# Row 0's q and k projected between the last expert's two stages, x^T of two rows on chip, last gates stored from ScalarE's queue

## The diff under test

- `project_z` of row 0's first half moves from behind the last expert's down stage to between its gate-and-up stage and its down stage. Its banks of `w` are 3 and 0 in place of 0 and 1. `round_z` moves ahead of the last gates' activation on ScalarE.
- The last expert's four gate stores are issued by ScalarE's queue, each behind its activation, and no longer by SyncE's queue ahead of `store_z`.
- `xs_hi` and `xs_lo` hold two rows, with a semaphore for each; row 1's loads stand behind the first two stacks. The load of x and of the gates of row 0 moves behind the stacks of groups 2 and 3.
- `z1` in DRAM becomes (2, 2, 128, 3, T): the three copies lie beside each other for each channel; `store_z` then writes a plain slice, and the stacks hold their 48 rows in the order (d, r).

```diff
 def store_z(sp, c, io, n):
...
-            dst = io.z1[n % 2, s].rearrange("h (r d) t -> h r d t", d=D1)[:, r]
-            sp.dma_start(dst, c.zt[:, part, s, :].bitcast(F32)).then_inc(c.z_stored, 16)
+            sp.dma_start(io.z1[n % 2, s, :, r], c.zt[:, part, s, :].bitcast(F32)).then_inc(c.z_stored, 16)
...
 # experts
+        def store(queue, e, i):
+            queue.wait_ge(g_done, NT * e + i + 1)
+            dst = io.gate1.rearrange("b (e k) c -> e b k c", e=E1)[bass.ds(e, 1), 2 * i:2 * i + 2]
+            queue.dma_start(dst.rearrange("o b k c -> (o b) k c"), go[:, i, :]).then_inc(g_stored, 16)
 # SyncE
-                store(E1 - 2)
-                store(E1 - 1)
+                for i in range(NT):
+                    store(sp, E1 - 2, i)
                 store_z(sp, c, io, 0)
 # ScalarE, ffn
+                    if last:
+                        act.wait_ge(a_bias_done, 1)
+                        for s in range(2):
+                            round_z(act, c, 0, s, w[:, 3 - 3 * s, :])
                     for i in range(NT):
...
                         act.activation(go[:, i, :], dn[:, i, 0:C], ACT.Silu).then_inc(g_done, 1)
+                        if last:
+                            store(act, e, i)
...
-                act.wait_ge(a_bias_done, 1)
-                for s in range(2):
-                    round_z(act, c, 0, s, w[:, s, :])
 # VectorE
-                    rest_z(dve, c, 0, s, w[:, s, :])
+                    rest_z(dve, c, 0, s, w[:, 3 - 3 * s, :])
 # TensorE, ffn, between the two stages
+                    if last:
+                        pe.wait_ge(a_hi_done, 2)
+                        pe.wait_ge(a_lo_done, 2)
+                        for s, ready in enumerate(((hid_done, NF1 * e + 4), (silu_done, NF1 * e + 5))):
+                            pe.wait_ge(ready[0], ready[1])
+                            project_z(pe, c, 0, s, w[:, 3 - 3 * s, :], (c.xt1_hi[:, :, 0:T], c.xt1_lo[:, :, 0:T]))
...
-                pe.wait_ge(a_hi_done, 2)
-                pe.wait_ge(a_lo_done, 2)
-                for s in range(2):
-                    project_z(pe, c, 0, s, w[:, s, :], (c.xt1_hi[:, :, 0:T], c.xt1_lo[:, :, 0:T]))
 # attention1
-        xs_hi, xs_lo = (t.sb(n, [P, NC, T], F32R) for n in ("xs_hi", "xs_lo"))
+        xs_hi, xs_lo = (t.sb(n, [P, 2, NC, T], F32R) for n in ("xs_hi", "xs_lo"))
...
-                    zq, zk = (io.z1[n % 2, s, g % 2 * HG:(g % 2 + 1) * HG].rearrange("(a e) r t -> e r a t", e=2) for s in range(2))
+                    heads = slice(g % 2 * HG * D1, (g % 2 + 1) * HG * D1)
+                    zq, zk = (io.z1[n % 2, s, heads].rearrange("(a e d) r t -> e (d r) a t", e=2, d=D1) for s in range(2))
...
                 load_stacks(0)
                 load_xs(0)
                 load_stacks(1)
-                sp.wait_ge(c.g_stored, 16 * NT * E1)
-                load_xg(0)
+                load_xs(1)
                 store_half(0, 1)
                 load_stacks(2)
                 load_stacks(3)
-                sp.wait_ge(vp_done, NT)
-                load_xs(1)
+                sp.wait_ge(c.g_stored, 16 * NT * E1)
+                load_xg(0)
```

More of the change, by code:

```diff
@@ L985, in load @@
                     load2(e)
[L987 to L992, removed]
                 for b in range(B):
@@ L1008, in _ @@
                     load(e + 2)
-                    store(e)
+                    for i in range(NT):
+                        store(sp, e, i)
                 sp.wait_ge(hi13, 2 * E1)
@@ L1200, in tokens, with ffn @@
                     return xt[:, k, :].rearrange("p (b e k) -> p b e k", b=B, e=E1)[:, :, bass.ds(e, 1), :].rearrange("p b o k -> p b (o k)")
-                def ffn(e, u):
+                def ffn(e, u, last=False):
                     pe.wait_ge(hi13, 2 * e + 2)
@@ L1251, in _ @@
                 for e in range(E1):
-                    ffn(e, e % 2)
-                pe.wait_ge(a_hi_done, 2)
-                pe.wait_ge(a_lo_done, 2)
-                for s in range(2):
-                    project_z(pe, c, 0, s, w[:, s, :], (c.xt1_hi[:, :, 0:T], c.xt1_lo[:, :, 0:T]))
+                    ffn(e, e % 2, last=e == E1 - 1)
 def attention1(nc, c, io):
@@ L1296, in attention1 @@
         sn_hi_done = t.sem("a_sn_hi_done")
-        xs_in = t.sem("a_xs_in")
+        xs_in = [t.sem(f"a_xs_in{r}") for r in range(2)]
         xg_in = t.sem("a_xg_in")
@@ L1340, in load_xs @@
                 def load_xs(b):
-                    sp.dma_start(xs_hi[:].bitcast(F32), io.xt1_hi[:, :, bass.ds(b * T, T)]).then_inc(xs_in, 16)
-                    sp.dma_start(xs_lo[:].bitcast(F32), io.xt1_lo[:, :, bass.ds(b * T, T)]).then_inc(xs_in, 16)
+                    sp.dma_start(xs_hi[:, b % 2].bitcast(F32), io.xt1_hi[:, :, bass.ds(b * T, T)]).then_inc(xs_in[b % 2], 16)
+                    sp.dma_start(xs_lo[:, b % 2].bitcast(F32), io.xt1_lo[:, :, bass.ds(b * T, T)]).then_inc(xs_in[b % 2], 16)
                 def load_xg(b):
@@ L1427, in project_half @@
                     if s == 0:
-                        pe.wait_ge(xs_in, 32 * b + 32)
+                        pe.wait_ge(xs_in[b % 2], 32 * (b // 2) + 32)
                     if b == 0:
@@ L1438, in project_half @@
                         pe.wait_ge(so_done, NT * (b - 3) + NT // 2 + s + 1)
-                    project_z(pe, c, 2 * b + u, s, bank, (xs_hi, xs_lo))
+                    project_z(pe, c, 2 * b + u, s, bank, (xs_hi[:, b % 2], xs_lo[:, b % 2]))
                 def project_v(b, i):
@@ L1446, in project_v @@
                     else:
-                        pe.wait_ge(xs_in, 32)
+                        pe.wait_ge(xs_in[0], 32)
                     for k in range(NC):
-                        xh, xl = (a[:, k, i * P:(i + 1) * P] for a in (xs_hi, xs_lo))
+                        xh, xl = (a[:, b % 2, k, i * P:(i + 1) * P] for a in (xs_hi, xs_lo))
                         pe.matmul(w[:, i % 2, 0:C], xh, wq_hi[:, k, 2 * C:], start=(k == 0), stop=False)
@@ L1803 @@
     io.xt1_lo = nc.dram_tensor("xt1_lo_scratch", (P, NC, B * T), F32, kind="Internal").ap()
-    io.z1 = nc.dram_tensor("z1_scratch", (2, 2, H1 // 2, S3, T), F32, kind="Internal").ap()
+    io.z1 = nc.dram_tensor("z1_scratch", (2, 2, P, 3, T), F32, kind="Internal").ap()
     io.out = nc.dram_tensor("out_dram", (B, T, C), F32, kind="ExternalOutput").ap()
```

## The program it belongs to

```python
B, T, C = 8, 512, 256            # rows, tokens, channels; 16 heads of 16 in the second attention; 8 experts
xn = layernorm(x)
# attention
q, k, v = (heads(xn @ w.T + b) for w, b in ((wq, bq), (wk, bk), (wv, bv)))
s = merge(softmax(q @ k.T / sqrt(16)) @ v) @ wo.T + bo
# experts: expert e sees tokens 64 e .. 64 e + 63 of every row
gate, up = einsum('becd,edf->becf', xn, w1), einsum('becd,edf->becf', xn, w3)     # d 256, f 704
g = silu(einsum('becf,efd->becd', silu(gate) * up, w2))
return x + s * g
```

## Where the time went without the edit

| what | us |
|---|---|
| device time, median of 3 runs (lowest, highest) | 2011.26 (2010.79, 2012.76) |
| the profiled execution's own time | 2010.16 |
| its span in the profile | 2008.4 |
| TensorE matmuls busy, of the span | 1849.8 (92%) |
| VectorE busy, of the span | 1411.8 (70%) |
| ScalarE busy, of the span | 1191.0 (59%) |
| last matmul of the experts' block, start | 1381.80 |
| first score of the second attention, start | 1406.38 |

### One profiled run, no edit

One profiled execution on the slowest core, in us unless ns is written; L12 is line 12 of the kernel. 1 busy time (PEld: TensorE's weight loads), 2 busy tenths in 40 slices (PEclk: granted clock), 3 DMA queues, 4 the chain that ended last, 5 costly groups with the idle time before them and its releaser, 6 DMA issues. The chain is left out here.

```text
span 2008.4 us, 32448 instructions
## 1 busy us (share of the span) xinstructions
PE 1849.8 (92%) x11568; PEld 1413.1 (70%) x11568; DVE 1411.8 (70%) x2881; ACT 1191.0 (59%) x2809; POOL 605.5 (30%) x958
## 2 busy tenths in 40 slices
PE   1999999999999999999999969995699999999997
PEld 1888888878878878888788758884455555555554
DVE  5785885885877858868858764442577777777773
ACT  3675674674665756756747655543366666665664
POOL 0354453452543543534435423222000110011012
PEclk9999999999999999999999989998699999999998
DMA  6111211111111111111101166332543544453421
GB/s 231 43 38 27 53 39 37 37 39 42 33 33 43 43 33 43 43 29 46 43 22 43 33 231 236 117 125 72 152 117 92 150 123 114 136 147 104 125 78 42
DMA packets 103279, 162.34 MB, mean 81 GB/s; under 512 B 11216, under 2 KB 52688, under 8 KB 102608
## 3 DMA queue, kind: packets, MB, share of 16 engines
q1 hardware_dynamic: 103120, 160.27, 28.6%
HBM read 80.55 MB, written 46.14 MB: 63 GB/s over the span
## 5 line engine op out<-in xcount | busy, mean ns | idle before, releaser
L1581 DVE TENSOR_REDUCE nm<-ps 128x1 f32<-128x512 f32 x512 | 338.4, 687 | 136.1 <-PE ps L1460 133.5
L1674 ACT ACTIVATE pt<-pst 128x512 f32<-128x512 f32 x512 | 290.3, 599 | 208.3 <-PE pst L1469 205.8
L805 POOL TENSOR_SCALAR pr<-pr,rinv 128x128 f32<-128x128 f32 (+3 forms) x512 | 263.2, 533 | 375.5 <-DVE rinv L693 375.5
L573 ACT ACTIVATE pr<-sc,nmax 128x128 f32<-128x128 f32 (+3 forms) x512 | 268.1, 527 | 143.4 <-DVE nmax L682 141.9
L682 DVE TENSOR_REDUCE nmax<-sc 128x1 f32<-128x128 f32 (+3 forms) x512 | 223.3, 485 | 77.2 <-PE sc L409 77.1
L1460 PE MATMUL ps<-kb,qb 96*128 96x512 f32 x512 | 237.0, 465 | 36.1 <-DMA kb<-z_scratch 24.2
L811 POOL TENSOR_TENSOR qk<-ra,rb 128x256 f32<-128x256 f32 x256 | 182.9, 735 | 206.7 <-DVE rb L704 171.1
L1460 PEld LDWEIGHTS ps<-kb,qb 96*128 96x128 f32 x512 | 97.7, 191 | 194.4 <-DVE nm L1581 123.3
L1469 PE MATMUL pst<-qb,kb 128*128 128x512 f32 x512 | 206.8, 406 | 3.6 <-ACT pt L1674 3.2
L421 PE MATMUL w<-ident,pr 128*128 128x128 f32 x1280 | 171.6, 281 | 25.7 <-DVE rb L704 19.7
L1416 POOL TENSOR_TENSOR so<-so,g_sb 128x256 f32<-128x256 f32 x32 | 23.5, 733 | 551.8 <-DVE so L1618 551.8
(11 more groups left out here) (213 smaller groups left out, 4229.5 us busy)
## 6 DMA issues: line engine op xcount, KB each, us to landing
k<-k SPq DMA_DIRECT2D x256, 128.0 KB, 2.2
z_scratch<-zt SPq DMA_DIRECT2D x96, 256.0 KB
qb<-z_scratch SPq DMA_DIRECT2D x64, 192.0 KB, 3.9
kb<-z_scratch SPq DMA_DIRECT2D x64, 192.0 KB, 4.1
raw<-in_w SPq DMA_DIRECT2D x16, 640.0 KB, 6.1
raw<-in_w SPq DMA_DIRECT2D x8, 704.0 KB, 4.3
xa<-in_x SPq DMA_DIRECT2D x2, 2048.0 KB, 13.8
x<-in_x SPq DMA_DIRECT2D x8, 512.0 KB, 4.0
```

Source lines behind the costliest of these rows:

```text
L573: act.activation(pr[:, h, SOFF[i]:SOFF[i] + (i + 1) * P], sc[:, bank, at:at + (i + 1) * P], ACT.Exp, bias=nmax[:, h, i:i + 1], accum_out=r ...
L805: pool.tensor_scalar(p, p, rinv[:, h, i:i + 1], 1.0, ALU.mult, ALU.mult).then_inc(scaled, 1)
L1581: dve.tensor_reduce(nm[:, g % 2, i, h:h + 1], ps[:, i % 2, :], AXX, ALU.max, negate=True).then_inc(max_done, 1)
L1674: act.activation(pt[:, g % 2, h, i, :], pst[:, i % 2, :], ACT.Exp).then_inc(exp_done, 1)
```

## On the chip

The edit saved 1.1% of the run time.

The kernel takes 1988.22 us (median of 4 runs, 1987.2 to 1991.2) against 2011.03 us for the kernel before (median of 4 runs, 2008.89 to 2012.76): 22.8 us less, ratio 0.989 with a 95% interval of 0.9872 to 0.9907. The profiled execution took 1987.64 us, with a span of 1985.8 us; TensorE's matmuls are busy 1847.7 us of it (1849.8 before), so nearly all of what went is idle time.

What follows compares the result with a forecast made beforehand. TensorE was taken to bound the kernel, all but always busy behind two idle gaps. 2011.3 - 11 (first gap) - 12.5 (second gap) = 1987.8 us; predicted 1988 us, between 1983 and 1996.

Steps and rivals of the forecast that it cites:

- Behind the stretch nothing takes the gain back: After the two gaps: TensorE is all but always busy for 1460 us, so their savings reach the end nearly whole.
- The first gap: TensorE's 24.2 us idle before the first score, for row 0's first stacks: score starts near 1395, not 1406.4, saving 11 us.
- The second gap: TensorE's 14.0 us wait for x^T of row 1: goes away with the load moved ahead, 12.5 us counted.
- The allowance of 1.5 us: Part of the 14.0 us wait for row 1's x^T not counted as gain, kept for ScalarE's wait for z stores.
- The plainer layout of z should issue a little faster and otherwise change nothing: z stores to DRAM: slightly faster issue, no other effect and no separate term in the sum.
- The early projection as what brings z forward: Experts' last block: z ready about 1376.5 us, its stores run beside the down stage and are issued by about 1383.

## Looking back

### Why the prediction was right

The main cause is that TensorE's two idle stretches shrank: the wait for row 0's first stacks of q and k, ahead of the second attention's first score, and the wait for row 1's x^T. Row 1's x^T, loaded early into a second buffer, took away the wait of 14.0 us for it; with that load alone moved back, the wait is there again with 8.1 us and the kernel takes 1996.8 us instead of 1988.2 (13.5 us less than the kernel before instead of 22.8). And z (row 0's q and k) goes to DRAM ahead of the last gates, so that the first score comes 7.7 us earlier; with the gates back ahead of z on SyncE's queue, 7.1 of these are lost and the kernel takes 1994.4 us (14.4 us less than the kernel before). Measured: 22.8 us less; forecast: 23.5.

- **Behind the stretch nothing takes the gain back: right.** From the turn of row 0's second group of heads (its score maxima transposed, 85.3 and 64.2 us from the experts' last Silu) the two traces stay 21.3 us apart, up to the first transpose of the last output (1990.72 and 1969.40 us).
- **The first gap, 11 us forecast: right in mechanism, too large by 3.3 us.** The forecast had the experts' block end at 1387.5 us, with ScalarE's last gate issue; that issue lasted 1.83 us and ended at 1388.3. The landing of row 0's stacks was put at 4 us as before; it took 6.6, since the gates' packets were still moving at about 50 GB/s with a tenth of the DMA engines. With the same stores spread over more engines it took 4.0 us and the first score came 2.1 us earlier. The prediction moved the gates to another queue and forgot that both queues' packets go through the same engines.
- **The second gap, 12.5 us forecast: too small by 1 us.** From the first score to row 1's projection it is 24.2 us and was 37.7, 13.5 less. The allowance of 1.5 us for a wait of ScalarE for the z stores was not needed; 0.4 us went to x^T of row 0.
- **"The plainer layout of z should issue a little faster and otherwise change nothing": too small in the issue, nearly right in effect.** The later six issues take half the time (3.10 us instead of 6.35) and the data move about twice as fast. But with the old layout put back the kernel takes 1989.0 us, within 1 us, and the first score comes 1.3 us later: the first six run beside the down stage and only their tail reaches the time of the gate issues, and the stacks made from the later ones still land before TensorE wants them.
- **The early projection as what brings z forward: only partly.** With it put back behind the down stage the first score is 3.2 us later and the kernel takes 1991.8 us. Without the gates' move it brings almost nothing (0.6 us together with the layout, to the first score), since it puts the gates 4.0 us later and z stands behind them.
- **Not foreseen: the last microseconds.** From the first transpose of the last output to the last matmul took 10.7 us before and 8.5 after, with these windows of 5 us (before, then after; the number behind POOL's is the granted clock):

```profile
1993.40:1998.40 5.00, 3.35 (x15) 2.95 (x16) 1.58 (x3) 1.17 (x2) 0.00 (x0) 0.55 0.00 0
1998.40:2003.40 5.00, 3.25 (x19) 3.05 (x18) 1.70 (x4) 0.00 (x0) 4.14 (x6) 0.77 0.00 0
```

```profile
1970.80:1975.80 5.00, 2.56 (x19) 2.09 (x20) 1.99 (x5) 1.07 (x2) 0.00 (x0) 1.00 0.01 2
1975.80:1980.80 5.00, 2.35 (x20) 2.12 (x18) 1.70 (x4) 0.00 (x0) 4.06 (x6) 1.00 0.00 0
```

Before, the clock was at 1.2 GHz for most of the first window and part of the second; after, it stayed at 2.4 GHz. In the traces of the two kernels and six variants this tail took 8.5 to 10.7 us, without order by what was changed, so I take it for spread and no effect of the change. Up to the end of the span 1.3 us of it are left. That the forecast came within 0.7 us of the gain is in part luck: its first term was 3.3 us too large, its second 1.0 too small, and the tail gave 1.3 that nobody forecast.

### What to carry to other kernels

Ask of each transfer what stands ahead of it on its queue, and move the load that is needed next ahead of the store that is only ready later; here a second buffer for one early load gave 17.3 us alone in the kernel before, more than all the rest. Moving the computation ahead brought 0.6 us while its store stood behind another that comes later, and is worth 3.2 us with that one out of the way: look at the whole path to the consumer. Moving a store to another queue frees the issue order, not the DMA engines: a small store on few engines (0.5 MB of gates here) still delays what shares them, 2.6 us at row 0's stacks. Compare traces from a common event just ahead of the change, since the stages before it can shift by as much as the part that is being measured.

### What the runs showed of the hardware

How many DMA engines a transfer keeps busy followed the outermost dimension of its access pattern. Stores of 128 KB with an outermost dimension of 2 on the DRAM side (the gates) kept 0.10 to 0.15 of the 16 engines busy, at about 50 GB/s; z stores of 256 KB with 8 outermost (the old layout) about half, mostly at 110 to 230 GB/s; with 128 outermost nearly all, at 330 to 460 GB/s. The busy share of the DMA engines in 40 slices during the z stores of row 0's second half, before (1421 to 1428) and after (1413 to 1418):

```profile
DMA  0000000256624335545564644456473643546445
```

```profile
DMA  0000000000000028999899999999998999899999
```

The Trainium skill ("DMA: Bandwidth & Descriptors", section "Why a DMA increments its semaphore by 16 and not by 1") says that the generator looks at the slowest dimension of both access patterns and takes the largest number of engines up to 16 that divides both sizes. That would be 2, 8 and 16 here; the traces agree, with shares of 0.10 to 0.15, about 0.5 and 0.9 or more. It also says in "Issuing engines are not separate DMA queues" that the queues of SyncE and ScalarE share the same engines, which the stacks' landing agrees with: 6.6 us beside ScalarE's gates, and 4.0 us where these were spread over more engines and had gone.

Issues also lasted longer with slow packets still ahead of them: the fourth gate issue 1.83 us against 0.48 for the third, and six z issues 7.68 us behind the gates on one queue against 4.08 without them. With the gates spread over more engines their eight issues took 1.10 to 1.13 us for each two, the last as short as the first. On one queue the z packets did not use the free engines either: 50 GB/s for 4 us behind the gates, where 215 GB/s moved over 7.6 us with the gates on the other queue and z stored at the same time. TensorE's granted clock was 0.50 (1.2 GHz) over the first 7 us from the first score, in seven of the eight traces, and 0.55 in that with the gates on SyncE's queue; TensorE had stood idle for 13 to 24 us ahead of it.
